# GpSimd sums the squares of the second normalization and adds bo; gates read PSUM; W1 folds move beside Q

**Trace summary.** How to read it: one execution, slowest core, us unless ns; L and a number is a source line. 1 busy time by engine, 2 the same in 40 slices (tenths; PEclk the granted TensorE clock), 3 DMA queues, 4 the chain that set the end, 5 groups by cost and what they waited for, 6 DMA issues and landing times.

```text
span 1524.9 us, 19349 instructions; the slowest of 8 cores (1518.9 to 1524.9 us)
## 1 busy us (share of the span) xinstructions
PE 1502.2 (99%) x7080; PEld 687.5 (45%) x7080; DVE 553.5 (36%) x909; ACT 462.7 (30%) x693; POOL 82.5 (5%) x59
## 2 busy tenths in 40 slices
PE   7999999999999999999999999999999999999999
PEld 4444444444444444444444444444444444444444
DVE  5757211577677887779510100101100101100101
ACT  3667101544654444450130130230230220320310
POOL 0545300000000000000000000000000000000000
PEclk9999999999999999999999999999999999999999
DMA  8668794757664447799402202201211211100201
GB/s 257 200 163 175 141 219 121 159 142 160 162 166 139 119 131 162 153 217 173 133 6 56 83 1 62 76 18 45 76 30 41 69 36 41 63 15 35 63 14 42
DMA packets 131515, 158.60 MB, mean 104 GB/s; under 512 B 94048, under 2 KB 94048, under 8 KB 128352
## 3 DMA queue, kind: packets, MB, share of 16 engines
q1 hardware_dynamic: 126432, 123.81, 29.8%
q0 software_dynamic: 2880, 25.17, 9.8%
q10 hardware_dynamic: 2112, 8.39, 2.0%
HBM read 109.12 MB, written 50.33 MB: 105 GB/s over the span
## 4 chain that ended last, share of the span: by engine, by line
PE 88%; DMA 5%; DVE 3%; issue 2%; ACT 1%; SPq 0%; DVEq 0%; ACTq 0%; POOL 0%; POOLq 0%
PE psum L383 29%; PE psum L375 25%; PE psum L247 13%; PE psum L315 7%; PE psum L470 6%; PE psum L290 5%; DMA w<-w1t 2%; DMA w<-w2t 1%; PE psum L364 1%; PE psum L347 1%; DVE bn L737 1%; PE psum L356 1%; DMA xa<-x 1%; DMA ln<-ln_tm 1%; DVE w L984 1%
## 5 line engine op out<-in xcount | busy, mean ns | idle before, releaser
L383 PE MATMUL psum<-w,h_sb 128*128 128x512 bf16 x2048 | 443.3, 379 | 1.2 <-DVE w L984 1.2
L375 PE MATMUL psum<-l3c,w 128*128 128x512 bf16 x2048 | 443.7, 379 | 0.3 <-ACT h_sb L678 0.3
L678 ACT ACTIVATE h_sb<-psum,cf 128x512 bf16<-128x512 f32 x256 | 175.2, 687 | 651.4 <-PE psum L375 651.4
L383 PEld LDWEIGHTS psum<-w,h_sb 128*128 128x128 bf16 x2048 | 200.3, 98 | 243.1 <-issue 1.7
L375 PEld LDWEIGHTS psum<-l3c,w 128*128 128x128 bf16 x2048 | 200.3, 98 | 242.2 <-issue 0.8
L1002 DVE TENSOR_TENSOR outc<-psum,x_sb 128x512 f32<-128x512 f32 x64 | 43.9, 691 | 626.5 <-PE psum L383 625.2
L247 PE MATMUL psum<-ln,wu_sb 128*128 128x512 bf16 x512 | 118.7, 379 | 0.0
L470 PE MATMUL psum<-wo_sb,prod 128*128 128x512 bf16 x512 | 116.5, 379 | 1.9 <-ACT ub L637 1.4
L247 PE MATMUL psum<-ln,wq_sb 128*128 128x512 bf16 x512 | 113.1, 379 | 0.0
L315 PE MATMUL psum<-keys,ln_tm 128*128 128x512 bf16 x512 | 111.5, 379 | 0.0
L290 PE MATMUL psum<-wk_sb,ln 128*128 128x512 bf16 x448 | 97.8, 379 | 1.9 <-DVE keys L794 1.2
(11 more groups left out here) (88 smaller groups left out, 773.0 us busy)
## 6 DMA issues: line engine op xcount, KB each, us to landing
x_sb<-x_d SPq DMA_DIRECT2D x8, 2048.0 KB, 10.5
out<-outc SPq DMA_DIRECT2D x64, 256.0 KB, 2.0
ln_d<-ln_tm SPq DMA_DIRECT2D x8, 1024.0 KB, 33.3
xa<-x ACTq DMA_DIRECT2D x4, 2048.0 KB, 10.8
xr<-x SPq DMA_DIRECT2D x4, 2048.0 KB, 14.0
x_sb<-x SPq DMA_DIRECT2D x4, 2048.0 KB, 16.8
w<-w1t POOLq DMA_DIRECT2D x8, 1024.0 KB, 10.3
x_d<-xr SPq DMA_DIRECT2D x4, 2048.0 KB, 7.3
```

The lines of the kernel that those rows point to most:

```text
L375: mm = e.matmul(b, w[:, k * 512 + (jc % 4) * 128:k * 512 + (jc % 4 + 1) * 128], ch(l3c[t % 2], k), start=(k == 0), stop=(k == 7), skip_gro ...
L383: return e.matmul(bank(b), h_sb[:, jc * T + u * 128:jc * T + (u + 1) * 128], w2_sb[jc // 4][:, (jc % 4) * D + hf * 512:(jc % 4) * D + (hf ...
L678: e.activation(h_sb[:, jc * T:(jc + 1) * T], bank(bank_of[("h", t, jc)]), AF.Gelu, bias=b1s[:, jc:jc + 1]).then_inc(a_h, 1)
```

**Old kernel.**

- time, median of 3 runs: 1530.53 us (1524.91 to 1530.85)
- the profiled execution: its time, its span: 1526.42 us, 1524.9 us
- spans of the 8 cores: 1518.9 to 1524.9 us
- busy, TensorE (matmul): 1502.2 us, 99%
- busy, VectorE / ScalarE / GpSimd: 553.5 / 462.7 / 82.5 us
- TensorE in the chain that ended last: 88%
- granted clock of TensorE, mean: 0.998

**Task.**

```python
x_n = layernorm(x)
q = relu(x_n @ Wq + bq); k = relu(x_n @ Wk + bk); v = x_n @ Wv + bv; u = x_n @ Wu + bu
kv = abs_clamp(einsum('nd,ne->de', k, v))        # per head, magnitude kept in 0.01..100
out = einsum('nd,de->ne', q, kv)                 # heads side by side again
out = layernorm(out) * ln_w + ln_b               # over the 1024 channels
x = x + (u * out) @ Wo + bo
y = layernorm(x)
lt = y[1:17]; even, odd = lt[::2], lt[1::2]      # 16 tokens give products m1, m2
h = gelu(y @ W1.T + scale * (y @ m1.T) + b1)     # "fold": scale*m1 is added to W1,
x = x + h @ W2.T + scale * (h @ m2.T) + b2       #  scale*m2 to W2
```

**Change tried.**

- Squares: for tiles 1 to 7 GpSimd adds the eight squared chunks into a float32 tile `acc`, splits it into two bfloat16 tiles (high part, rest), and TensorE multiplies these two instead of the eight chunks, after O. Tile 0 keeps its eight products.
- bo: GpSimd, not VectorE, adds bo to x. Its weight loads are issued between these pieces of work, in another order of waits.
- Gates: ScalarE adds ln_b to z in place; VectorE's gate reads U out of PSUM and adds bu there. The eviction of U by ScalarE is gone.
- Folds of W1 chunks 0 to 3 are done before and after the scaling in tiles 3, 4, 5 and 7, chunk 4 among tile 7's gates; before, they lay among the residuals of O.
- Attention groups 6 and 7 come after the first two groups of O.

```diff
@@ group_order
-        if t < 7:
-            order.append(("at", t + 1, 6))
-            order.append(("at", t + 1, 7))
         for g in range(8):
             order.append(("o", t, g))
+            if g < 2 and t < 7:
+                order.append(("at", t + 1, g + 6))
@@ buffers, evictions
-    ub = [at("ub%d" % i, T, F32, HO + 16 * KB + 2 * KB * i) for i in range(3)]
+    acc = at("acc", T, F32, HO + 16 * KB)
+    s_hi, s_lo = at("s_hi", T, BF16, HO + 18 * KB), at("s_lo", T, BF16, HO + 19 * KB)
-    evicts = {..., "u": (a_u, 8), ...}
+    evicts = {..., "u": (v_pr, 8), ...}
@@ TensorE
-        def stats2(t, c):
-            if c == 0 and t:
-                e.wait_ge(a_r2, 2 * t - 1)
-            e.wait_ge(a_s2, 8 * t + c + 1)
-            e.matmul(bank(1), jm[:], sq2[c % 2][:], start=(c == 0), stop=(c == 7), ...)
+        def stats2(t):
+            e.wait_ge(a_r2, 2 * t - 1)
+            e.wait_ge(g_st, 10 * t)
+            e.matmul(bank(1), jm[:], s_hi[:], start=True, stop=False, ...)
+            e.matmul(bank(1), jm[:], s_lo[:], start=False, stop=True, ...).then_inc(p_s2, 1)
...
                     if c >= 2:
                         attn(t + 1, c - 2)
-                    if c >= 4:
-                        stats2(t + 1, c - 4)
-            if t < 7:
-                attn(t + 1, 6)
-                attn(t + 1, 7)
             for g in range(8):
...
-                if t < 7 and g < 4:
-                    stats2(t + 1, g + 4)
+                if t < 7 and g < 2:
+                    attn(t + 1, g + 6)
+            if t < 7:
+                stats2(t + 1)
@@ ScalarE
-        def evict_u(t, c):
-            e.wait_ge(p_u, 8 * t + c + 1)
-            ...
-            e.activation(ub[n % 3][:], bank(bank_of[("u", t, c)]), AF.Identity, bias=bus[:, c:c + 1])
+        def shift_z(t, c):
+            e.wait_ge(v_z2, 8 * t + c + 1)
+            e.activation(zb[c][:], zb[c][:], AF.Identity, bias=lnbs[:, c:c + 1]).then_inc(a_zb, 1)
@@ VectorE
-            e.scalar_tensor_tensor(ch(prod, c), zb[c][:], lnbs[:, c:c + 1], ub[n % 3][:],
-                                   ALU.add, ALU.mult).then_inc(v_pr, 1)
+            e.scalar_tensor_tensor(ch(prod, c), bank(bank_of[("u", t, c)]), bus[:, c:c + 1],
+                                   zb[c][:], ALU.add, ALU.mult).then_inc(v_pr, 1)
...
         for t in range(NT):
-            (t == 0: add_bo of tile 0)
+            if t:
+                shift3(t - 1)
+            fold = {4: 1, 5: 2, 7: 3}.get(t)
+            if fold is not None:
+                for k in range(4):
+                    fold_piece(fold, k)
             for c in range(8):
                 scaled(t, c)
-                if t and c == 2:
-                    shift3(t - 1)
-            (t > 0: add_bo of tile t)
             if t == 3:
                 (oddf)
+                for k in range(8):
+                    fold_piece(0, k)
+            if fold is not None:
+                for k in range(4, 8):
+                    fold_piece(fold, k)
             for c in range(8):
+                gate(t, c)
                 if t < 7 and c >= 2:
                     center(t + 1, c - 2)
-                gate(t, c)
-            if t < 7:
-                center(t + 1, 6)
-                center(t + 1, 7)
+                if t == 7:
+                    fold_piece(4, c)
             for g in range(8):
                 residual(t, g)
-                if t >= 3:
-                    fold_piece(t - 3, g)
+                if t < 7 and g < 2:
+                    center(t + 1, g + 6)
@@ GpSimd
-        for b in range(3):
-            e.dma_start(out=w1_sb[b][:], in_=w1_d[b]).then_inc(d_w1[b], 16)
-            e.wait_ge(d_w1[b], 16)
-        e.wait_ge(p_q, 64)
-        for b in (3, 4):
-            e.dma_start(out=w1_sb[b][:], in_=w1_d[b]).then_inc(d_w1[b], 16)
-            e.wait_ge(d_w1[b], 16)
+        def add_bo(t):
+            e.wait_ge(d_xr[t % 2], 16 * (t // 2 + 1))
+            ...
+            for u in range(4):
+                e.tensor_add(sub(xr[t % 2], u), sub(xr[t % 2], u), bo_b[:]).then_inc(g_xb, 1)
+        def split(n):
+            e.wait_ge(g_st, n)
+            e.tensor_copy(s_hi[:], acc[:]).then_inc(g_st, 1)
+            e.wait_ge(g_st, n + 1)
+            e.tensor_sub(s_lo[:], acc[:], s_hi[:]).then_inc(g_st, 1)
+        def square_sums(t):
+            n = 10 * t - 10
+            for c in range(8):
+                e.wait_ge(a_s2, 8 * t + c + 1)
+                if n + c:
+                    e.wait_ge(g_st, n + c)
+                if c == 0:
+                    e.tensor_copy(acc[:], sq2[0][:]).then_inc(g_st, 1)
+                else:
+                    e.tensor_add(acc[:], acc[:], sq2[c % 2][:]).then_inc(g_st, 1)
+            if t > 1:
+                e.wait_ge(p_s2, t + 7)
+            split(n + 8)
+        add_bo(0)
+        e.wait_ge(d_w["wo"], 16)
+        for t in range(1, NT):
+            if t > 1:
+                add_bo(t - 1)
+            if t == 7:
+                e.wait_ge(p_q, 64)
+                e.dma_start(out=w1_sb[3][:], in_=w1_d[3]).then_inc(d_w1[3], 16)
+            square_sums(t)
+            if t < 4:
+                e.dma_start(out=w1_sb[t - 1][:], in_=w1_d[t - 1]).then_inc(d_w1[t - 1], 16)
+        add_bo(7)
+        e.wait_ge(d_w1[3], 16)
+        e.dma_start(out=w1_sb[4][:], in_=w1_d[4]).then_inc(d_w1[4], 16)
+        e.wait_ge(d_w1[4], 16)
         e.wait_ge(p_u, 56)
         e.dma_start(out=w2_sb[0][:], in_=w2_d[0]).then_inc(d_w2[0], 16)
         e.wait_ge(d_w2[0], 16)
```

More of the change, by code:

```diff
@@ L215, in build_nc @@
     p_kk, a_kv, v_kvc = [sem(n) for n in ("p_kk", "a_kv", "v_kvc")]
[L216 to L220, removed]
+    p_q, a_q, p_at, v_at, p_u, p_o, v_x1, g_xb = [
+        sem(n) for n in ("p_q", "a_q", "p_at", "v_at", "p_u", "p_o", "v_x1", "g_xb")]
+    p_m2, a_m2, a_s2, p_s2, g_st, a_r2, v_z2, a_zb, v_pr = [
+        sem(n) for n in ("p_m2", "a_m2", "a_s2", "p_s2", "g_st", "a_r2", "v_z2", "a_zb", "v_pr")]
     v_b3, v_m3, a_r3, v_n3, a_a3 = [sem(n) for n in ("v_b3", "v_m3", "a_r3", "v_n3", "a_a3")]
@@ L224, in build_nc @@
     p_h, a_h, p_y, v_yb, v_out = [sem(n) for n in ("p_h", "a_h", "p_y", "v_yb", "v_out")]
-    evicts = {"q": (a_q, 8), "at": (v_at, 8), "u": (a_u, 8), "o": (v_x1, 8),
+    evicts = {"q": (a_q, 8), "at": (v_at, 8), "u": (v_pr, 8), "o": (v_x1, 8),
               "h": (a_h, NHC), "y0": (v_out, 0)}
@@ L358, in mean2, with first_stats2 @@
             mm.then_inc(p_m2, 1)
-        def stats2(t, c):
-            if c == 0 and t:
-                e.wait_ge(a_r2, 2 * t - 1)
-            e.wait_ge(a_s2, 8 * t + c + 1)
+        def first_stats2(c):
+            e.wait_ge(a_s2, c + 1)
             e.matmul(bank(1), jm[:], sq2[c % 2][:], start=(c == 0), stop=(c == 7),
+                     skip_group_check=True).then_inc(p_s2, 1)
+        def stats2(t):
+            e.wait_ge(a_r2, 2 * t - 1)
+            e.wait_ge(g_st, 10 * t)
+            e.matmul(bank(1), jm[:], s_hi[:], start=True, stop=False, skip_group_check=True)
+            e.matmul(bank(1), jm[:], s_lo[:], start=False, stop=True,
                      skip_group_check=True).then_inc(p_s2, 1)
@@ L445, in pe @@
                 if t == 0:
-                    stats2(0, j)
+                    first_stats2(j)
             if t == 0:
@@ L627, in square2 @@
             e.wait_ge(v_at, 8 * t + c + 1)
-            if 8 * t + c >= 2:
-                e.wait_ge(p_s2, 8 * t + c - 1)
-            e.activation(sq2[c % 2][:], ch(xc2, c), AF.Square).then_inc(a_s2, 1)
-        def evict_u(t, c):
-            e.wait_ge(p_u, 8 * t + c + 1)
[L634 to L638, removed]
+            if t and c >= 2:
+                e.wait_ge(g_st, 10 * t - 11 + c)
+            elif t:
+                e.wait_ge(p_s2, 8)
+                if t > 1:
+                    e.wait_ge(g_st, 10 * t - 12 + c)
+            elif c >= 2:
+                e.wait_ge(p_s2, c - 1)
+            e.activation(sq2[c % 2][:], ch(xc2, c), AF.Square).then_inc(a_s2, 1)
+        def shift_z(t, c):
+            e.wait_ge(v_z2, 8 * t + c + 1)
+            e.activation(zb[c][:], zb[c][:], AF.Identity, bias=lnbs[:, c:c + 1]).then_inc(a_zb, 1)
         def rstd2(t):
-            e.wait_ge(p_s2, 8 * t + 8)
+            e.wait_ge(p_s2, t + 8)
             if t:
@@ L672, in evict_h @@
                 if jc == 16:
+                    e.wait_ge(p_s2, 15)
+                if jc == 22:
                     e.wait_ge(v_pr, 64)
                 if jc == 28:
-                    e.wait_ge(v_xb, 32)
+                    e.wait_ge(g_xb, 32)
             elif jc == 0:
@@ L710, in act @@
             for c in range(8):
-                evict_u(t, c)
+                shift_z(t, c)
                 if t == 2:
@@ L719, in act @@
             if t < 7:
-                for c in (5, 6, 7):
+                for c in range(5, 8):
                     square2(t + 1, c)
@@ L898, in gate @@
                 e.wait_ge(v_pr, n)
-            e.wait_ge(a_u, n + 1)
-            e.wait_ge(v_z2, n + 1)
```

(40 more changed lines are left out.)

**Estimate beforehand.** TensorE, busy 99% of the span, was taken to bound the kernel. Products -9, moved work -1, vanished wait for W2's folds -1 and late weights +7.5 summed to -3.5 us: 1527 us, range 1519 to 1536.

**Effect.** About level: a run takes 0.47% less time than it did.

The changed kernel takes 1520.59 us (median; the kernel before beside it 1530.53). The ratio is 0.9953, 95% interval 0.9932 to 0.9973: about 7 us faster, 0.47%. The two medians lie 10 us apart because the few runs of the kernel before that were taken beside it scatter (1524.91 to 1534.56); in 30 later ones its median is 1526.84. In some executions of any kernel here the cores of one die run at a lower granted clock and take longer, and all times, medians and ratios of this document leave these executions out. The profiled execution spans 1517.1 us against 1524.9.

The account below looks back on a forecast made before the run.

Parts of the forecast that it names:

- 42 products fewer: Squares of tiles 1 to 7: eight products become two, 42 fewer on TensorE at 0.22 us, worth 9.1 us.
- moving them is worth about 1 us: Evictions of U, waits at O's start and bo additions on VectorE lay in TensorE's shadow; moving them gains about 1 us.
- GpSimd's new work fits in a tile: Adding 128x512 takes 1.1 us; sum and split done about 11 us into O's 14; no wait in tiles 1 to 6.
- the weight loads of tile 7 start late, and TensorE pays 7 to 9 us: W1 chunk 4 issued about 6 us into tile 7; folds end at 84 to 86, TensorE reaches hidden chunk 28 at 76.
- a wait of 1 us for W2's folds, ahead of FFN2, vanishes: TensorE's wait for the folds of W2 goes away, counted as -1 us in the sum.
- gates of tile 7 cost 1 us: Gates of tile 7 standing behind the fold of W1 chunk 4 may cost 1 us more.

**Why the prediction was near, and which step was off.**

The kernel became faster because TensorE, which is busy 98% to 99% of the span, has 42 products fewer. The prediction put them at 0.22 us each, 9.1 us. That held: with six products put back into each of seven tiles, in a kernel that loads W1's chunk 4 ahead of the additions of bo, the period of a tile went from 45.33 to 46.62 us and tile 7 began 9.2 us later. The kernel went from 1520.9 to 1527.7 us, 6.9 and not 9.1 more, as TensorE then came later to FFN1 and waited less for weights (0 to 3.2 us instead of up to 7.0).

The prediction forecast -3.5 us in all (1527), and about -7 were measured (1520.6, ratio 0.9953, interval 0.9932 to 0.9973). In the profiled executions the terms came to -9.1 for the products, -4.2 for waits and +6.8 for late weights. Point by point:

- **The step that failed: "moving them is worth about 1 us"**, said of the evictions of U, the waits at O's start and the additions of bo. Up to tile 7 the profiled cores gained 12.2 us, of which 9.1 are products: 3.1 us are waits. Tile 7 itself gave 1.1 more. So the term was 4.2, not 1. The price had been read off the idle time of O's row of the page, 1.9 us. That row shows too little: each late start of O was 0.39 us, of which the idle column has 0.23, because the ends of products are modelled. And it is one row of several: tile 2 lost about 1 us more to products that waited for squares, and tile 7 had a wait of 0.35 for an eviction and one of 0.40 for a gate. Starts of stages show all of this: before, most tiles took 47.0 us, where their 216 products need 46.6; now they take 45.3, which is 210 products and nothing else. With the gates and the attention groups changed alone the period fell by these 0.4 us, but tile 0 grew by 1.3 and no gain in the kernel's time showed (ratio 1.0011, 0.9978 to 1.0043). This fits the view that part of the gain needs bo to be off VectorE, but no run has that change alone.
- **That GpSimd's new work fits in a tile: right.** An addition of 128x512 took 1.16 us (1.1 estimated), and the split of the sum ended 3.6 us before TensorE asked for it (589.8 against 593.4). TensorE had no wait in tiles 1 to 6. The four additions of bo took 9.3 us, where 8.5 had been worked out from one with other operands. The Trainium skill's page "GPSIMD Engine Reference", section "4.1 Engine selection", puts two-input work on GpSimd at about twice VectorE's time; the traces agree, with 2.36 us against VectorE's 1.22 for an addition of two float32 tiles of 128x1024.
- **That the weight loads of tile 7 start late, and TensorE pays 7 to 9 us: the size came out nearly right, in part by luck, and the way was another.** Chunk 4 of W1 was issued 5.1 us into tile 7 (6 forecast) and landed at 18.3 (19 forecast); hidden chunks 8 to 31 took 6.8 us longer. But the loads behind it were shorter than forecast: chunk 7 landed at 75.0 us and its folds ended at 80.6, where 78 to 80 and 84 to 86 stood in the sum. I expected a wait for the fold of W1 chunk 7 at hidden chunk 28, which TensorE would have reached at 76; I estimate from these numbers that it would have been 4.6 us. The wait came at hidden chunk 17 and was 3.9 us: the fold of chunk 5 held back a tiny shift in VectorE's queue, that held back the normalization in ScalarE's queue, and that the evictions which free TensorE's banks. The other 2.7 us were low clock: a granted clock of 0.50 in the 5 us behind the wait. The Trainium skill's page "TensorE: Matmul & The Clock Gate", section "Part 1", says that the idle array falls to half its clock; the trace agrees.
- **That the loads are the cause was shown by experiment.** With the load of chunk 4 issued ahead of the additions of bo, four cores had no wait at all in FFN1 of tile 0 and ended at 1505.9 to 1509.4 us. The other four waited 4.6 to 7.0 us for chunk 7 itself, and so the kernel stayed at 1520.9 us. With only the shift moved ahead of the fold of chunk 5, the wait went from hidden chunk 17 to hidden chunks 24 and 28 and grew, and the kernel took 1529.6 us.
- **That a wait of 1 us for W2's folds, ahead of FFN2, vanishes: wrong.** TensorE still waits 1.25 us there. The profile names a fold of W2, but folds are not what it waits for: on a core of the kernel that loads chunk 4 first, they had begun 12.5 us before FFN2, and the wait was 1.25 us all the same. In the kernels before and after the change, FFN2 starts 0.46 us after ScalarE's last eviction of FFN1 ends, and the kernel has its first product wait for that eviction's bank.
- **That gates of tile 7 cost 1 us, as they stand in VectorE's queue behind the fold of W1 chunk 4: no cost seen.** VectorE waited 1.9 us for the chunk, and TensorE had no wait in tile 7.

TensorE still sets the time of this kernel. What limits a further gain ahead of the FFN is the transfers around the change from attention to FFN. In the kernel before, the weights came just in time, with no wait in hidden chunks 8 to 31; now what TensorE gains before them it partly loses there. When two transfers of the FFN were held back until W1 was folded, with chunk 4 of W1 loaded first, FFN1 ran without waits (at most 0.2 us) on all cores, but one 1 MB load of W2 then took 41.7 us and the kernel 1533.2. That neighbouring cores of this chip compete for memory is likely, as of two of them mostly one waited and ended 6 to 13 us later, but no run isolated it. An order of transfers that serves both W1 and W2 was not found.

**What to carry to other kernels.**

When work comes off the engine that bounds a kernel, ask at once what arrives just in time at the next stage: here 13.3 us were gained and 6.8 given back. Read small waits by the period from stage to stage and not by the idle column. In an in-order queue, put a small operation that others wait for ahead of one that waits for a transfer, but first see what it will set free: here it started 3.5 MB of traffic into the loads that mattered, and the kernel took 1529.6 us instead of 1520.6.

**What the hardware showed that was not expected.**

VectorE can stand still for GpSimd. In the changed kernel a 128x4 operation of VectorE took 3.27 us where it takes 0.16 in every tile of the kernel before:

```profile
318.36 9.27 POOL L1143 TENSOR_TENSOR x_sb<-x_sb,bo_b 128x1024 f32<-128x1024 f32 x4
...
324.39 3.27 DVE L932 SCALAR_TENSOR_TENSOR nbt<-mv,rst 128x4 f32<-128x4 f32 x1 [0.80 <-ACT rst L660]
```

It ended at 327.66, when GpSimd's four additions ended (327.63). The same happened in five of the eight tiles (2.15 to 3.33 us); in the other three the operation took 0.16 to 0.23. The first of four fold pieces in tile 7 likewise took 2.80 us instead of 0.74, and ended with the additions. The residual's additions, with one input from PSUM, and the statistics kept their 0.69 us beside the same additions. The Trainium skill's page "SBUF — State Buffer", section "SBUF: two separate sides", says that a VectorE operation with two SBUF inputs and a GpSimd operation that reads SBUF lock each other out, each for the length of an instruction. The trace agrees on the lock. It lasted longer than one instruction in three of the five tiles: at 2.32 us each, the third addition above ended near 325.3, and VectorE, waiting since 324.39, didn't get in before the fourth. TensorE had no wait in these tiles.

TensorE's clock: waits up to 1.3 us left the granted clock at 1.00, the wait of 3.9 us took it to 0.68 over 10 us, and one of 7.0 us to 0.66. In between it went both ways: in the changed kernel a wait of 2.15 us on core 1 took it to 0.83, and one of 2.21 us on core 5 left it at 1.00.
